# Half of the second layer's features in three rounded pieces in every other unit of a graph layer

### What is the reference?

```python
h = relu(layernorm(x))
e = relu(raw @ W_e1.T + b_e1) @ W_e2.T + b_e2      # edges: 64 -> 256 -> 256
gated = e * (clip(edge_attr[:, 0:1], 0, 1) + 0.01)
edge_emb = gated @ W_le.T + b_le
msg = relu(h[src] + edge_emb)
aggr = segment_sum(msg, dst)
u = (h + aggr) @ W_g1.T + b_g1
out = x + relu(layernorm(u) * ln_g + ln_b) @ W_g2.T + b_g2
```

### Which lines change?

In even units the features with k=0 are written by ScalarE into a rounded tile `hr`; VectorE makes the rest `hl = max(LA, 0) - hr` (new function `hidden_low`). `wc` is split the same way, once, for its k=0 half: `wcr[:, 0]` rounded, `wcr[:, 1]` the rest. The second layer then adds three rounded products for k=0 (hr with both parts of the weights, hl with the rounded part); k=1, and both halves in odd units, stay in fp32. ScalarE's round is put in another order: the relu of unit u+2 comes first, then the messages of u, then the rounding of the features of u+4 and the seed of u+2; the node steps `lift`, `window_out` and `root` come ahead of these last two.

```diff
+        wcr = sb("wcr", [P, 2, D], F32R)
...
-                link(eng, eng.tensor_copy(c2r[0:1, :], c2[0:1, :]))
-                eng.tensor_tensor(c2r[32:33, :], c2[0:1, :], c2r[0:1, :].bitcast(F32),
+                eng.tensor_copy(c2r[0:1, :], c2[0:1, :])
+                link(eng, eng.tensor_copy(wcr[:, 0, :], wc[:, 0, :]))
+                eng.tensor_tensor(c2r[32:33, :], c2[0:1, :], c2r[0:1, :].bitcast(F32), ALU.subtract)
+                eng.tensor_tensor(wcr[:, 1, :], wc[:, 0, :], wcr[:, 0, :].bitcast(F32),
                                   ALU.subtract).then_inc(s_wt, 1)
...
+                hr = sb("hr", [P, 512], F32R, c)
+                hl = sb("hl", [P, 512], F32R, c)
...
+                def split(u, k):
+                    return u % 2 == 0 and k == 0
...
-                            eng.activation(hh[:, u % 2, k, :], LA[k][:, :], ACT.Relu).then_inc(r_hh, 1)
+                            eng.activation(hr[:, :] if split(u, k) else hh[:, u % 2, k, :], LA[k][:, :],
+                                           ACT.Relu).then_inc(r_hh, 1)
...
                     raw_high(eng, 2)
+                    raw_high(eng, 3)
+                    hidden_high(1)
                     eng.wait_ge(s_wt, 2)
                     for u in range(UNITS):
-                        if u + 3 < UNITS:
-                            raw_high(eng, u + 3)
-                        if u + 1 < UNITS:
-                            hidden_high(u + 1)
                         t = TILE_AFTER.get(u // GU - 1)
                         if u % GU == 6 and t is not None:
                             lift(t)
-                        if 1 <= u < UNITS - 1:
-                            seed(u + 1)
+                        if u + 2 < UNITS:
+                            hidden_high(u + 2)
                         message_high(u, 0)
                         message_high(u, 1)
                         if u % GU == 0 and u >= GU:
                             window_out(u // GU - 1)
                         if u % GU == 4 and t is not None:
                             root(t)
+                        if u + 4 < UNITS:
+                            raw_high(eng, u + 4)
+                        if u + 2 < UNITS:
+                            seed(u + 2)
...
+                    def hidden_low(u):
+                        if u >= 2:
+                            eng.wait_ge(r_l2, 2 * (u - 2) + 2)
+                        eng.wait_ge(r_hh, 2 * u + 1)
+                        eng.scalar_tensor_tensor(out=hl[:, :], in0=LA[0][:, :], scalar=0.0, in1=hr[:, :].bitcast(F32),
+                                                 op0=ALU.max, op1=ALU.subtract).then_inc(r_hl, 1)
...
                         total(u, 1)
+                        if u + 2 < UNITS and split(u + 2, 0):
+                            hidden_low(u + 2)
...
+                            if u >= 1 and split(u - 1, k):
+                                eng.wait_ge(r_hl, (u - 1) // 2 + 1)
...
+                        if split(u, 0):
+                            eng.wait_ge(r_hl, u // 2 + 1)
...
-                                for k in range(2):
-                                    last = eng.matmul(o, hh[:, u % 2, k, e0:e0 + P], wc[:, k, :],
-                                                      start=False, stop=(j == 1 and k == 1), skip_group_check=seeded)
+                                if split(u, 0):
+                                    eng.matmul(o, hr[:, e0:e0 + P], wcr[:, 0, :], start=False, stop=False,
+                                               skip_group_check=seeded)
+                                    eng.matmul(o, hr[:, e0:e0 + P], wcr[:, 1, :], start=False, stop=False,
+                                               skip_group_check=seeded)
+                                    eng.matmul(o, hl[:, e0:e0 + P], wcr[:, 0, :], start=False, stop=False,
+                                               skip_group_check=seeded)
+                                else:
+                                    eng.matmul(o, hh[:, u % 2, 0, e0:e0 + P], wc[:, 0, :], start=False, stop=False,
+                                               skip_group_check=seeded)
+                                last = eng.matmul(o, hh[:, u % 2, 1, e0:e0 + P], wc[:, 1, :],
+                                                  start=False, stop=(j == 1), skip_group_check=seeded)
```

More of the change, by code:

```diff
@@ L482, in edge_path @@
                 r_hh = sem("r_hh", c)
+                r_hl = sem("r_hl", c)
                 r_l2 = sem("r_l2", c)
@@ L748, in _ @@
                     raw_low(eng, 2)
+                    hidden_low(0)
                     eng.wait_ge(s_sl, 1)
```

### What does the profiler show before the change?

One profiled execution on the slowest core, in us unless ns is written; L12 is line 12 of the kernel. 1 busy time (PEld: TensorE's weight loads), 2 busy tenths in 40 slices (PEclk: granted clock), 3 DMA queues, 4 the chain that ended last, 5 costly groups with the idle time before them and its releaser, 6 DMA issues.

```text
span 2335.7 us, 34919 instructions
## 1 busy us (share of the span) xinstructions
PE 2293.4 (98%) x10492; PEld 1962.9 (84%) x10492; DVE 1918.6 (82%) x3747; ACT 1590.5 (68%) x3112; POOL 1686.7 (72%) x1679
## 2 busy tenths in 40 slices
PE   5999999999999999999999999999999999999998
PEld 4788888888888888888888888888888888888886
DVE  7888888888888888888888888888888888888885
ACT  7676666666666666676766666666666766666674
POOL 6777777777777777777777777777777777777773
PEclk9999999999999999999999999999999999999999
DMA  9554444444444445444444444444445444444441
GB/s 312 161 156 145 147 150 150 147 142 147 149 151 143 147 143 154 145 145 145 148 150 148 144 147 144 146 155 145 143 144 157 144 147 141 153 150 144 144 150 55
DMA packets 136343, 349.07 MB, mean 149 GB/s; under 512 B 32018, under 2 KB 58324, under 8 KB 136148
## 3 DMA queue, kind: packets, MB, share of 16 engines
q0 software_dynamic: 77376, 211.39, 31.2%
q1 hardware_dynamic: 58772, 135.37, 16.9%
HBM read 333.82 MB, written 12.82 MB: 148 GB/s over the span
## 4 chain that ended last, share of the span: by engine, by line
PE 96%; POOL 1%; DMA 1%; ACT 1%; DVE 0%; issue 0%; SPq 0%; ACTq 0%; DVEq 0%; POOLq 0%
PE bank L828 59%; PE bank L844 16%; PE bank L806 8%; PE bank L807 8%; PE bank L861 2%; PE bank L875 2%; POOL x_sba L371 1%; PE bank L851 1%; PE bank L868 0%; ACT ha L350 0%; DMA x_sba<-in_x 0%; PE bank L874 0%; PE bank L860 0%; DMA hx<-gather_table,sidx 0%; DMA gather_table<-x_sba 0%
## 5 line engine op out<-in xcount | busy, mean ns | idle before, releaser
L578 POOL DMA_INDIRECT hx<-gather_table,sidx x1612 | 1647.7, 1022 | 601.6 <-issue 475.5
L828 PE MATMUL bank<-wc,hh 128*128 128x256 f32 x6448 | 1458.5, 380 | 0.0
L828 PEld LDWEIGHTS bank<-wc,hh 128*128 128x128 f32 x6448 | 1218.5, 190 | 167.6
L601 ACT ACTIVATE mhl<-bank 128x512 fp32r<-128x512 f32 x806 | 482.0, 598 | 701.8 <-DVE bank L676 698.7
L676 DVE SCALAR_TENSOR_TENSOR bank<-bank,gt,hx 128x256 f32<-128x256 f32 x1612 | 710.1, 487 | 301.3 <-PE bank L828 290.6
L686 DVE SCALAR_TENSOR_TENSOR mhl<-bank,mhl 128x512 fp32r<-128x512 f32 x806 | 549.2, 686 | 47.6 <-ACT mhl L601 1.2
L594 ACT COPY bank<-c 128x512 f32<-128x512 f32 x802 | 450.3, 609 | 0.0
L844 PE MATMUL bank<-mhl,oh 128*128 128x512 f32 x1612 | 441.1, 396 | 0.5 <-DVE mhl L686 0.5
L589 ACT ACTIVATE hh<-bank 128x512 f32<-128x512 f32 x806 | 437.9, 599 | 0.2 <-PE bank L807 0.2
L806 PE MATMUL bank<-rhi,w1r 128*128 128x512 f32 x806 | 395.2, 490 | 5.8 <-ACT hh L589 5.1
L844 PEld LDWEIGHTS bank<-mhl,oh 128*128 128x128 f32 x1612 | 304.6, 189 | 71.4 <-DVE mhl L686 0.9
(11 more groups left out here) (93 smaller groups left out, 479.0 us busy)
## 6 DMA issues: line engine op xcount, KB each, us to landing
raw<-in_attr_m SPq DMA_DIRECT2D x202, 512.0 KB, 3.6
hx<-gather_table,sidx POOLq DMA_INDIRECT x1612, 2.8
x_sba<-in_x SPq DMA_DIRECT2D x12, 512.0 KB, 8.9
gather_table<-x_sba SPq DMA_DIRECT2D x12, 512.0 KB, 7.8
xt<-in_x SPq DMA_DIRECT2D x48, 128.0 KB, 3.9
out<-xt SPq DMA_DIRECT2D x48, 128.0 KB
dst_i<-in_dst_m SPq DMA_DIRECT2D x1, 805.5 KB
sidx<-in_src_m SPq DMA_DIRECT2D x1, 805.5 KB
```

The costliest lines, as they stand in the source:

```text
L578: eng.indirect_dma_start(out=hx[:, u % NX, j, :], out_offset=None, in_=tables, in_offset=bass.IndirectOffsetOnAxis(ap=sidx[:, t:t + 1], ax ...
L601: eng.activation(mh[:, u % 2, 2 * q:2 * q + 2, :], LB[(2 * u + q) % 4][:, :].rearrange("p (j n) -> p j n", j=2), ACT.Relu).then_inc(r_mh, 1)
L828: last = eng.matmul(o, hh[:, u % 2, k, e0:e0 + P], wc[:, k, :], start=False, stop=(j == 1 and k == 1), skip_group_check=seeded)
```

### How fast was the old version?

| | before |
|---|---|
| median of 3 runs | 2336.51 us (2335.81 to 2336.70) |
| profiled execution: its own time, its span | 2337.51 us, 2335.7 us |
| TensorE (PE) busy | 2293.4 us, 98% |
| VectorE (DVE) busy | 1918.6 us, 82% |
| GpSimd (POOL) busy | 1686.7 us, 72% |
| ScalarE (ACT) busy | 1590.5 us, 68% |
| second layer's matmuls (line 828) | 6448 records, 1458.5 us |
| granted TensorE clock | 0.996 of full |

### Did it help?

The edit saved 2.6% of the run time.

The changed kernel takes 2274.70 us (median of 8 runs, 2273.91 to 2275.74) against 2336.64 us for the kernel before (8 runs, 2335.51 to 2337.53): a ratio of 0.9736, 95% interval 0.9725 to 0.9746, or 61.9 us less. The forecast was 2265 us, 2245 to 2300 us. The profiled execution took 2275.78 us, its span is 2274.1 us.

What follows compares the result with a forecast made beforehand. TensorE was taken to bound the loop; 202 even units gaining 0.28 to 0.44 us each save 57 to 89 us, middle 74, from 2336.64 us; with a few microseconds of GpSimd loss, 2265 us, range 2245 to 2300 us.

Steps and rivals of the forecast that it cites:

- ScalarE's new order: ScalarE's round in the loop: hidden features come about a unit earlier, leaving time for VectorE's extra subtraction; no size given.
- The price of a rounded matmul: Second layer, even units: twelve added rounded matmuls of 256 columns, 0.107 to 0.12 us each, together 1.28 to 1.44 us.
- the prediction's 74: Middle, in us, of the forecast gain over 202 even units, given as 57 to 89 us.
- The passes of fp32: Second layer, even units: four fp32 matmuls less, eight passes at 0.215 us each, so 1.72 us go.
- The few microseconds of loss from GpSimd: GpSimd's gathers and issue gaps fill 473 of 500 us; with 484 us little room, so a few microseconds lost.
- VectorE's step: One more 128x512 subtraction per even unit, 0.686 us; VectorE reaches some 445 of 484 us, 92%, still behind TensorE.
- its 66 us of waits for TensorE: VectorE's idle time over 500 us in the loop: 66 us are waits for TensorE, so VectorE stays behind it.
- The strongest way to the other side: Second layer: unoverlapped weight loads pace twelve matmuls at 0.19 us, 113 us more, 2450 us; slower by over 0.2% at 0.07.

### Why was the prediction right, and where its size was off?

The main cause is TensorE's shorter stream. The loop is bound by TensorE, without a gap in the middle 500 us before and after. In each of 202 even units, four fp32 matmuls of 256 columns (0.431 us each) give way to twelve rounded ones (0.118 us each): 1.73 us become 1.41 us, and 202 times 0.31 us is 63 us, against 61.9 measured. Adding one more rounded product per edge tile cost 95 us, 0.117 us for each of 808 matmuls, so the price holds in the measured time and not only in the trace. The pieces without ScalarE's new order took 2277.5 us, and the new order without the pieces 2334.1 us.

**The price of a rounded matmul was the step that was mis-sized.** The prediction read it from two starts around a single such matmul, 0.11 us apart, and took 0.107 to 0.12 us, the middle at 0.1135. It is 0.117 to 0.118 us, near the range's upper end, and no row shows 0.107. The gain is a small difference between two large sums, so 4 ns on each of twelve matmuls in 202 units took 10 us off it: 63 us in place of 73, the middle of the forecast's 57 to 89 us (the prediction's 74 is a slip). The price could have been read closer before the change. The same step, from a lone rounded matmul of 256 columns to the next line's start, stands elsewhere in the trace of the kernel before as

```profile
1233.08 0.28 PE L874 MATMUL bank<-g2r,onr 128*128 128x256 f32 x1
1233.20 1.03 PE L875 MATMUL bank<-wg,rt 128*128 128x256 f32 x4
```

which is 0.12 us, and of 83 such steps between 300 and 2200 us 60 read 0.12 us and 23 read 0.11 us, 0.117 us on average. The Trainium skill, "TensorE: Matmul & The Clock Gate", section "Back-to-back issue gap", lists 262 cycles for 256 columns at 2.4 GHz as the gap of an isolated matmul; the estimate from it is some 109 ns. The trace shows 118 ns at a granted clock of 1.00, and the measurement decides. What the extra 9 ns are was not tried.

**The passes of fp32 were sized rightly.** 0.215 us a pass was forecast, and odd units of the changed kernel show 0.431 us for two. The Trainium skill, "FP8 and Floating Point Precision", section "TensorE Precision Notes", says that true fp32 takes four passes through the array, high and low parts multiplied crosswise. The trace shows two records for each matmul, but their 0.431 us are 3.7 times the 0.118 us of a rounded matmul, which fits four passes better than two. The three pieces leave out the smallest of these products.

**The few microseconds of loss from GpSimd did not come.** The forecast added 2 to 3 us, because gathers and their issue gaps filled 473 of 500 us. With 3% more gathers in the same stretch they fill 368.8 + 101.4 = 470 us: mean gather 1002 ns instead of 1023, and shorter gaps. The 473 us were no floor. This error went the other way than the price of the matmul and hid a part of it: without the added loss the forecast would have been some 2263 us, 12 us from the measured time instead of 10.

**VectorE's step cost nothing, as forecast.** With the subtraction left out in all units but the first the kernel took 2276.5 us against 2274.7, a difference within the intervals. Its busy time was forecast at 445 of 484 us, 92%; it is 440.77 of 500 us, 88%. The prediction counted on its 66 us of waits for TensorE to keep it behind. They did fall, to 4.5 us, but ScalarE's new order by itself already brings them to 6.3 us and makes VectorE wait 83.2 us for ScalarE's messages instead. It is these waits that the step fills: 74.4 us with the step left out and 45.2 us with it, 29 us less against 31.6 us in which the step is busy.

**ScalarE's new order was given a part that it doesn't have.** The prediction said that it leaves time for the extra step. With the old order, the pieces, and the subtraction moved to the head of VectorE's round the kernel took 2277.5 us, and the order by itself changed 2336.3 to 2334.1 us, at most 4.4 us. It moves ScalarE's waits from VectorE's sums to TensorE's first layer, and neither was on the path.

**The strongest way to the other side**, weight loads that can't overlap and so pace short matmuls at 0.19 us, would have given 2450 us. The records of 0.19 us start 0.12 us apart in the changed kernel, so loads overlap.

### What carries over to other kernels?

In a loop where TensorE has no gap, price a replaced matmul by starts over a whole group, not by record lengths or by one lone pair: here three rounded products of 256 columns cost 0.354 us against 0.431 us in fp32, and a fourth would turn the gain into a loss. A difference of two near-equal sums deserves a range as wide as the reading error of each term times its count. Before crediting a reordering, or charging an added step, look for waits of the bounding engine on it: ScalarE's order and 139 us of VectorE's work both moved the end by no more than the measurement can tell.

### What did the runs show of the hardware beyond this?

VectorE's instructions cover less time when they follow each other without a wait. The gated sums have mean records of 484 to 487 ns in both kernels, but busy time per sum is 157.9 / 358 = 0.441 us before and 153.1 / 364 = 0.421 us after, where VectorE hardly waits for TensorE: records of neighbours overlap. Its share rose by less than the added step: per unit 413.84 us over 89.6 units (1434 records of line 828 at 16 each) is 4.62 us, and 440.77 us over 92 units (736 records of line 863 at 8 each) is 4.79 us, 0.17 us more where half of 0.687 us was added. ScalarE's order accounts for most of the rest: by itself, at the same 2297 matmuls of TensorE, it lowers VectorE's busy time in the stretch from 413.84 to 403.52 us, 4.50 us a unit, so the step adds 0.29 us to that.
